# Order of TensorE's work in the attention loop: context products in pairs at every second head, score products of two quarters back to back, table products spread over the head

## The diff under test

In each head TensorE's order was: for every quarter t: scores t, (at t = 0) one context block, transposes t, (at t = 0 and 1) two table parts. After the change: scores 0, scores 1, (at every second head) two context blocks one behind the other, then transposes 0, table parts 0 and 1, transposes 1, scores 2, transposes 2, table parts 2 and 3, scores 3, transposes 3. ScalarE's order of copies and exponentials follows: table copies at t = 0 and 2 instead of 0 and 1. No product is added or left out.

```diff
             def body(b, last):
                 for hh in range(NH):
                     n, m = NH * b + hh, hh + LEAD
+                    scores(n, hh, 0)
+                    scores(n, hh, 1)
+                    if (hh - TURN) % 2 == 0 and not early(b, hh, TURN + GH):
+                        k, at = (hh - TURN) % GH, hh - TURN - (hh - TURN) % GH - GH
+                        for ahead in range(2):
+                            context(n - TURN - k - GH, b - 1 if at < 0 else b, at % NH // GH, k + ahead)
                     for t in range(QT):
-                        scores(n, hh, t)
-                        if t == 0 and not early(b, hh, TURN + GH):
-                            k, at = (hh - TURN) % GH, hh - TURN - (hh - TURN) % GH - GH
-                            context(n - TURN - k - GH, b - 1 if at < 0 else b, at % NH // GH, k)
+                        if t >= 2:
+                            scores(n, hh, t)
                         if not early(b, hh, TURN):
                             turn(n - TURN, (hh - TURN) % NH, t)
-                        if t < 2 and not (last and m >= NH):
-                            for part in (2 * t, 2 * t + 1):
+                        if t % 2 == 0 and not (last and m >= NH):
+                            for part in (t, t + 1):
                                 tables(n + LEAD, b + m // NH, m % NH, part)
...
                         if not early(b, hh, TURN):
                             exponent(n - TURN, (hh - TURN) % NH, t)
-                        if t < 2 and not (last and m >= NH):
-                            for part in (2 * t, 2 * t + 1):
+                        if t % 2 == 0 and not (last and m >= NH):
+                            for part in (t, t + 1):
                                 keep_tables(n + LEAD, m, part)
```

## What the kernel has to compute

```python
q, k, v = split_heads(...)                      # B, 16 heads, 512, 16
scores = einsum('bhqd,bhkd->bhqk', q, k) / scale
c2p = take_along_axis(einsum('bhqd,hpd->bhqp', q, pos_k), c2p_idx) / scale
p2c = swapaxes(take_along_axis(einsum('bhkd,hpd->bhkp', k, pos_q), p2c_idx), -1, -2) / scale
probs = softmax(scores + c2p + p2c)
ctx = einsum('bhqk,bhkd->bhqd', probs, v)
```

## The kernel as it stood

| | before |
|---|---|
| device time, median | 4814.31 us |
| span of the profiled execution | 4812.8 us |
| TensorE matmul busy, whole span | 4458.1 us, 93% |
| VectorE / ScalarE / GpSimd busy | 72% / 55% / 38% |
| stretch 1900 to 3900 us (attention): TensorE busy | 1967.41 us of 2000.00 |
| same stretch: VectorE / ScalarE busy | 1795.02 / 1450.95 us |
| same stretch: heads (336 first table copies, so 336 heads) | 5.95 us a head |
| same stretch: granted TensorE clock, DMA rate | 1.00, 393 GB/s |
| mean of one exponential / one table copy on ScalarE | 607 / 618 ns |

### One profiled run, no edit

The page is one execution under the profiler, slowest core; times in us unless marked ns, Lnnn a source line. Parts: engine busy times, 40 slices in busy tenths (PEclk is TensorE's granted clock), DMA queues, the critical chain, the costliest instruction groups (busy, mean ns, idle before and its releaser), DMA issues. The chain is left out here.

```text
span 4812.8 us, 91190 instructions
## 1 busy us (share of the span) xinstructions
PE 4458.1 (93%) x29638; PEld 3211.4 (67%) x30068; DVE 3474.9 (72%) x9116; ACT 2667.1 (55%) x5083; POOL 1843.6 (38%) x4431
## 2 busy tenths in 40 slices
PE   6999999599999999999999999999999997883599
PEld 5777777367777677776777766776777675773466
DVE  3333333289988888898888988898988886776511
ACT  1222222267777777777777777777777773441121
POOL 1222222244444444444444444444444442330032
PEclk9999999799999999999999999999999998885599
DMA  5888888899999999999999999999999995662033
GB/s 166 279 282 280 280 279 281 266 399 392 396 392 391 392 393 393 392 394 393 393 392 393 395 392 391 394 390 396 391 394 392 391 385 183 213 205 84 9 93 83
DMA packets 684018, 1540.33 MB, mean 320 GB/s; under 512 B 50211, under 2 KB 286163, under 8 KB 683475
## 3 DMA queue, kind: packets, MB, share of 16 engines
q1 hardware_dynamic: 674646, 1523.26, 85.7%
q0 software_dynamic: 6144, 8.52, 1.0%
q10 hardware_dynamic: 2816, 3.41, 0.3%
HBM read 753.82 MB, written 781.21 MB: 319 GB/s over the span
## 5 line engine op out<-in xcount | busy, mean ns | idle before, releaser
L985 ACT ACTIVATE a_probsT<-a_ps_m_t 128x512 f32<-128x512 f32 x2048 | 1228.2, 607 | 827.5 <-PE a_ps_m_t L925 827.5
L1047 DVE CUSTOM_DVE_ANT_1 a_scored<-a_ps_m_s,a_bias 128x512 f32<-128x512 f32 x2048 | 1399.1, 683 | 293.2 <-PE a_ps_m_s L916 281.3
L925 PE MATMUL a_ps_m_t<-a_ident,a_scored 128*128 128x128 f32 x8192 | 1257.0, 276 | 0.5 <-ACT a_probsT L985 0.5
L925 PEld LDWEIGHTS a_ps_m_t<-a_ident,a_scored 128*128 128x128 f32 x8192 | 935.2, 141 | 433.2 <-DVE a_scored L1054 431.2
L979 ACT ACTIVATE a_skew_in<-a_ps_m_tab 128x512 f32<-128x512 f32 x2048 | 1128.2, 618 | 66.0 <-PE a_ps_m_tab L902 37.8
L1054 DVE TENSOR_SCALAR a_scored<-a_scored,a_top_of 128x512 f32<-128x512 f32 x2048 | 1038.7, 527 | 0.0
L871 POOL TENSOR_SCALAR_AFFINE_SELECT a_bias<-a_bias 128x128 f32<-128x128 f32 (+2 forms) x2560 | 975.0, 407 | 35.1
L862 POOL COPY a_bias<-a_high 128x128 f32<-128x128 f32 (+1 forms) x1024 | 360.5, 381 | 1568.3 <-DMA a_bias<-d_skew 1568.3
L916 PE MATMUL a_ps_m_s<-a_ident,a_bias 128*128 128x128 f32 x5120 | 895.2, 273 | 21.6 <-ACT a_skew_in L979 0.2
L916 PEld LDWEIGHTS a_ps_m_s<-a_ident,a_bias 128*128 128x128 f32 x5120 | 688.9, 141 | 177.8 <-issue 1.0
L902 PE MATMUL a_ps_m_tab<-a_tabs,a_stack 128*128 128x256 bf16 x4096 | 709.6, 276 | 77.2 <-DMA a_ident<-in_ident 31.2
(11 more groups left out here) (192 smaller groups left out, 3545.7 us busy)
## 6 DMA issues: line engine op xcount, KB each, us to landing
d_skew<-a_skew_in SPq DMA_DIRECT2D x512, 1024.0 KB, 8.5
a_bias<-d_skew SPq DMA_DIRECT2D x512, 896.0 KB, 9.5
a_stack<-d_stack SPq DMA_DIRECT2D x256, 512.0 KB, 9.9
p_xt<-in_xT SPq DMA_DIRECT2D x31, 2048.0 KB, 10.5
d_stack<-p_extra SPq DMA_DIRECT2D x64, 512.0 KB, 3.2
d_ctx<-a_ctx_sb SPq DMA_DIRECT2D x128, 256.0 KB, 8.9
d_stack<-p_part_q SPq DMA_DIRECT2D x64, 384.0 KB, 2.8
d_stack<-p_part_k SPq DMA_DIRECT2D x64, 384.0 KB, 3.4
```

The costliest lines, as they stand in the source:

```text
L925: mm = pe.transpose(m_t[:, k % 2, t * P:(t + 1) * P], scored[:, hh % SCORED, t, k * P:(k + 1) * P], ident[:])
L985: nc.scalar.activation(turned_at(hh // GH, hh % GH, k), m_t[:, k % 2], ACT.Exp, scale=SCALE).then_inc(turned, 1)
L1047: nc.vector.tensor_tensor_reduce(split(scored[:, hh % SCORED, t]), split(m_s[:, t % 2]), extra, 1.0, -3.0e38, ALU.add, ALU.max, top_of[:, ...
```

## Forecast, written ahead of the run

The prediction took TensorE to bound the attention stage, busy 1967 of 2000 us. 256 pairs of heads at 0.1 us more, plus some waiting on writes, made about +34 us: 4848 us, range 4765 to 4925.

## Timing with the edit

Run time went up by 1.6%.

The changed kernel takes 4887.62 us in the median (4883.49 to 4900.89, 4 runs) against 4814.11 us, the median of four executions of the kernel before: a ratio of 1.0162, 95% interval 1.0144 to 1.018. It is slower by 1.6%, more than twice the +34 us that was forecast. The profiled execution has a span of 4899.1 us, 86.3 us above that of before; it is the slowest of the four, so what is read from its trace adds up to somewhat more than the 73.5 us between the medians.

What follows compares the result with a forecast made beforehand.

Steps and rivals of the forecast that it cites:

- Saving on TensorE: Paired context blocks and less waiting in the second table group: TensorE's work for two heads falls from 11.84 to about 11.2 us.
- Loop of the unequal heads: VectorE lags in the short head, runs dry in the long: 12.0 us for two heads, 0.1 us above before.
- TensorE leg: TensorE's part of the two-head loop: 5.7 us from scores 1 to scores 3 of the long head, 0.2 us handover.
- VectorE leg: VectorE's part of the two-head loop, before TensorE's part: 5.4 + 0.7 us.
- Waits for transfers: Table copies end about 1 us later in the head; some waiting on writes, included in the +34 us.
- no slack: Table write of 8.5 us must land before the copy two heads on: 8.5 + 3.3 us is 11.8 us.
- The strongest other way: VectorE's lag is smaller, the two-head loop closes at 11.6 us, kernel 4755 us; chance of faster 0.33.

## Review

### Why the prediction was wrong

**The measured outcome.** The kernel became slower, 4887.62 against 4814.11 us, ratio 1.0162 (1.0144 to 1.018). The main cause is that the table copies end later in each head, on transfers that have little room. The copies hold SyncE's queue: against VectorE's last addition of a head the DRAM write of the tables goes out 1.3 us later than before and, behind it, the read of the skewed bias 0.5 us later, and the transfers, which take 7.6 and 9.6 us, often no longer land in time. Holding back that write by as much in the kernel before, with every compute engine's program as it was, made it slower by 0.9% (1.0074 to 1.0108). Cutting about 10% of the bytes from the changed kernel (most of each load of queries and keys left out), with every order kept, brought it from 4887.62 to 4818.1 us, and VectorE's waits for the bias in 2000 us of the attention from 67.2 to 18.9 us, where the kernel before had 19.1.

**Direction, slower: right, but for the wrong term, and so by luck.** The forecast was 4848 us, +34 us, of which 26 us were a slower loop of TensorE and VectorE and 8 us waits for transfers; measured +73.5 us. The loop became faster and the waits far larger. The 4887.62 us lie within the stated range of 4765 to 4925 us, but the change is more than twice the forecast one.

**Saving on TensorE (right).** The prediction took 0.1 to 0.25 us for pairing two context blocks and about 0.2 us per head for the wait in the second table group. Measured: two blocks hold TensorE 1.84 us instead of 1.96, and the second table group 0.43 instead of 0.64 us. With the table parts alone moved, TensorE's work without waits was 11.4 us for two heads, where it was 11.83.

**Loop of the unequal heads (mechanism right, size and sign wrong).** Call a head with two context blocks long and one without short. The prediction said that VectorE falls behind in the short head, holds the score products of quarter 1 (scores 1) of the long head with the context pair behind them, and then runs dry, 12.0 us for two heads, 0.1 us above before. (Against the 11.84 us of the rows before it is 0.16 us, or 41 us for 256 pairs and not 26; 0.1 us is right only against the mean of 11.90 us.) The trace shows just that pattern: scores 1 of the long head wait 0.29 us for VectorE, and VectorE idles 1.0 to 1.25 us ahead of quarter 2. But the loop closes at 11.70 us when undisturbed (the tenth percentile of 170 pairs of heads), 0.13 us below before. The TensorE leg, predicted as 5.7 + 0.2 us, measured 5.91 us (scores 1 at 2529.27, last addition of the long head at 2535.18). The VectorE leg, predicted as 5.4 + 0.7 = 6.1 us, measured 5.79 us (2523.48 to 2529.27). The mis-sized term is VectorE's work in a head. 5.4 us was the distance of two additions less the one idle gap that the rows named; run back to back, from the last addition of the long head to that of the short one, it takes 2528.53 - 2523.48 = 5.05 us. Most of the difference is one subtraction, which in the kernel before took 0.77 us:

```profile
2509.57 0.77 DVE L1054 TENSOR_SCALAR a_scored<-a_scored,a_top_of 128x512 f32<-128x512 f32 x1
```

Its counterpart in the stretch of 5.05 us took 0.50 us; why the first one is longer stays open. By the loop alone the change would have gained 33 us, if the transfers had kept up.

**Waits for transfers (named, but far too small: the step that failed).** The prediction saw that the copies end about 1 us later, that the write must land two heads on, and called it "no slack", but put only some 8 us on it, 34 less 26. Measured: the mean time of two heads lies 0.53 us above the undisturbed one, where it was 0.07 us, which is 118 us more over 256 pairs. The loop that it did write out, copies, write and the next copies, was not the limit in the changed kernel: 3.2 us of copies and 8.0 us to landing, in the mean, leave 1.1 us. Two things were missed. First, it looked at the write alone; larger is the read behind it on SyncE's queue. SyncE waited 264.3 us in 2000 us on VectorE's last addition before the change, which was slack of that queue, and 2.9 us after it. VectorE's waits for the late bias rose by 48.1 us, ScalarE's for the write by 22.3 us and for GpSimd by 13.1 us. Second, it priced the mean and not the spread: at heads 6 and 14 the load of values and a store of the context stand between write and read, and there the read goes out 2.4 us late, where it was 0.8 to 0.9 us. The two pairs of heads, of eight in a sequence, that need these reads take 13.1 to 13.2 us in the mean, where the quiet ones of the same kernel take 11.8.

**What each half of the change does.** With the table parts moved and the context blocks in their old places: 0.9995 of before (0.9984 to 1.0006), TensorE's gain wholly given back in waits (VectorE 220.0 us for the bias, ScalarE 196.8 us for the write, in 2000 us). There the prediction's "no slack" came true: copies 3.3 us, write 8.5 us and 0.1 us to the next copy are the 11.90 us of two heads. With the context pairs and scores 1 moved and the tables in their old place: 5121.85 us in one execution, 6.5% slower, two heads 13.11 us. VectorE and ScalarE wait for no transfer there; the second table group waits for ScalarE's copies between transposes 1 and scores 2.

**The strongest other way** was a loop of 11.6 us and 4755 us. The undisturbed loop came close to it, 11.70 us; the waits for transfers kept that time away.

**What stays open.** It is not shown how much of the loss is lateness and how much the rate of the transfers. Two heads move 4.68 MB; in 11.70 us that is 400 GB/s, where the kernel before ran at 393 GB/s, the one with only the tables moved at 393 GB/s too, and no run held more than 399 GB/s over any 50 us of the stretch. So even with every issue in time the 33 us may not have been there; no run tests it. The write held back in the old kernel adds 0.22 us for two heads (12.12 against 11.90) to the waits, about half of the 0.46 us that the change adds. That the rest comes from the new loop having no idle time to absorb a late block is argued, not shown; the old order has VectorE idle for 0.5 us in each head. Putting the read ahead of the write on SyncE's queue does not help: the changed kernel then took 5371.65 us, since the write then lands in 10.6 us and the two staging buffers make that a loop of 14.1 us. A kernel with the context pairs and the table parts a little earlier was not tried, nor a write issued on another engine's queue.

### What to carry to other kernels

Before an engine's products are moved later, look up what is issued from their results, what stands behind that issue on the same in-order queue, and how long that queue has been waiting for the next thing: here SyncE's 264.3 us of waiting on VectorE fell to 2.9 us. Look also at the rate that the shorter time would ask of the transfers: 400 GB/s here, where 393 was measured. Price waits by the worst recurring head (here the one with a load of values), not by medians. And take an engine's work per iteration from a stretch in which it runs back to back, where there is one, not from a period less its longest gap.

### What the runs showed of the hardware

- The busy share of the DMA engines did not tell how near the transfers were to their limit: 1.02 at 393 GB/s, and the queues still added up to 98% at 357 GB/s, in the kernel with the context pairs and the tables in their old place. Landing times told more: the same 1024 KB write took 5.7 us there (median in the stretch), 6.3 us at 354 GB/s with the small loads of queries and keys, 7.6 us in the changed kernel and 8.6 us before the change.
- The order of two issues half a microsecond apart moved 3 us: the write right behind the read landed in 10.6 us instead of 7.6, and the read in 8.6 instead of 9.6.
- An issue on SyncE is not of one length: the read's took 0.52 us as a rule and 1.34 us behind the load of values, the context store's 1.13 us there.
- Eight more context matmuls behind eight of the same kind added 0.86 us (1.91 against 1.05 us), two waves of four at 0.43 us.
- The transfers of this kernel's attention ran at 393 GB/s in two kernels whose TensorE work differed (11.83 and 11.4 us for two heads), and both took 11.90 us for two heads.
